# Later routing steps, a 256-column down product, and two equal groups of blocks in the last expert layer

## What was changed

Four things are changed together. The groups are batches 0 and 1 (36 blocks) and batches 2 and 3 (35 blocks). The routing of a batch is spread over a longer time: the transposes of the normalised rows stand at the end of the attention body, and logits, choice and placing come one body later, so that batch 2's logits and all after them stand behind the attention layer. GpSimd sends 30 of the 48 tiles ahead of the blocks and the other 18 one by one between the results of blocks. The down product multiplies the high part of the hidden rows with the high and the low weights in one matmul of 256 columns into two halves of a bank; ScalarE weights the first half, and VectorE adds the weighted second half. Batch 2 is brought back behind the last block, as batch 3 is.

```diff
-EARLY = BATCHES - 1
-A_BLOCKS, B_BLOCKS = 48, 23
+EARLY = BATCHES // 2
+A_BLOCKS, B_BLOCKS = 36, 35
+AHEAD = (EARLY * TILES + 2) * K3
-        WH = sb("WH", [P, W_COLS], F16)
-        WL = sb("WL", [P, W_COLS], F16)
+        W = sb("W", [P, 2, W_COLS], F16)
+        WH, WL = W[:, 0, :], W[:, 1, :]
@@ sync, after the last fetch
-            bring(2)
             for i in range(Y_RING):
                 sp.wait_ge(put[i], 16 * ((BLOCKS - 1 - i) // Y_RING + 1))
+            bring(2)
             bring(3)
@@ gpsimd
+            steps = [(q, k, t) for q in range(BATCHES) for k in range(K3) for t in range(TILES)]
+            for q, k, t in steps[:AHEAD]:
+                send(q, k, t)
             for j in range(BLOCKS):
                 give(j // UNROLL, j % UNROLL)
+                if AHEAD + j < len(steps):
+                    send(*steps[AHEAD + j])
@@ scalar, attention body of the last layer
+                    if l == 3 and b > 1:
+                        send_turn(b - 2)
                     copy(b, 0)
                     copy(b, 1)
+                    if l == 3 and b > 1:
+                        send_high(b - 2)
...
-                    if send:
-                        send_norm(b - 1)
                     query(*after)
                     copy(b, 2)
-                    if send:
-                        send_turn(b - 1)
                     copy(b, 3)
-                    if send:
-                        send_high(b - 1)
...
+                    if l == 3 and b > 1:
+                        send_exp(b - 2)
...
                     if send:
-                        send_exp(b - 1)
+                        send_norm(b - 1)
@@ tensor, attention body of the last layer
+                    if l == 3 and b > 1:
+                        pe.wait_ge(D["normed"], 3 * (b - 2) + 2)
                     turn_normal(*after)
-                    values(b, 0)
                     if l == 3 and b > 1:
                         pe.wait_ge(s["normed"], TILES * (b + r0))
-                        send_count(b - 2)
+                        send_logits(b - 2)
+                    values(b, 0)
...
-                    if send:
-                        send_turn(b - 1)
                     if left:
                         scores_next(b + 1, 0)
-                    if send:
-                        pe.wait_ge(s["normed"], TILES * (b + r0) + 1)
-                        send_logits(b - 1)
                     values(b, 2)
+                    if l == 3 and b > 1:
+                        pe.wait_ge(s["normed"], TILES * (b + r0) + 2)
+                        send_count(b - 2)
                     values(b, 3)
...
                     project(b)
+                    if send:
+                        send_turn(b - 1)
@@ tensor, down product of a block
-                    dst = pb[6 + u % 2][:, 0:P]
-                    mm(dst, ones16[0:2, :], bd2[:, bass.ds(e * P, P)], start=True, stop=False)
+                    dst = pb[6 + u % 2][:, 0:2 * P]
+                    pair = dst.rearrange("p (a d) -> p a d", a=2)
                     for c in range(4):
-                        ins = pairs(dst, (hh3[u % H_RING][:, c, :], hl3[u % H_RING][:, c, :]),
-                                    wpair(W_DOWN3 + c * P + e * 512), False, c == 3)
-                    ins.then_inc(s["dn"], 1)
+                        both = W[:, :, bass.ds(W_DOWN3 + c * P + e * 512, P)]
+                        if c < 3:
+                            mm(pair, hh3[u % H_RING][:, c, :], both, start=c == 0, stop=False)
+                        if c == 0:
+                            mm(dst[:, 0:P], ones16[0:2, :], bd2[:, bass.ds(e * P, P)], start=False, stop=False)
+                        mm(dst[:, 0:P], hl3[u % H_RING][:, c, :], both[:, 0, :], start=False, stop=False)
+                    mm(pair, hh3[u % H_RING][:, 3, :], both, start=False, stop=True).then_inc(s["dn"], 1)
@@ vector, block loop: result(i, u) is called behind split of block u + 2
+                def result(i, u):
+                    dve.wait_ge(s["part"], UNROLL * i + u + 1)
+                    stt(y3[u % Y_RING], pb[6 + u % 2][:, P:2 * P], blk[u][:, W_WEIGHT:W_WEIGHT + 1], y3[u % Y_RING],
+                        ALU.mult, ALU.add).then_inc(s["y"], 1)
@@ vector, between the attention layer and the blocks
-                send_rank(BATCHES - 2)
-                send_place(BATCHES - 2)
                 send_ln(BATCHES - 1, *range(LN3 + 1))
                 send_table(0)
+                send_logits(BATCHES - 2)
+                send_choose(BATCHES - 2)
+                send_row(0)
+                send_low(BATCHES - 2)
+                send_rank(BATCHES - 2)
+                send_place(BATCHES - 2)
                 send_logits(BATCHES - 1)
-                send_row(0)
+                send_low(BATCHES - 1)
                 send_choose(BATCHES - 1)
                 send_rank(BATCHES - 1)
                 send_place(BATCHES - 1)
```

More of the change, by code:

```diff
@@ L90 @@
 assert A_BLOCKS >= EARLY * SEQ * K3 // P + E3 - 1
-assert B_BLOCKS >= SEQ * K3 // P + E3 - 1
+assert B_BLOCKS >= (BATCHES - EARLY) * SEQ * K3 // P + E3 - 1
 LATE_ROW = EARLY * SEQ
+AHEAD = (EARLY * TILES + 2) * K3
 H_RING, Y_RING = 4, 6
@@ L261, in build @@
                 for j in range(2)]
-        ld = sems("ld", "first", "x0", "rows", "x", "att", "small", "const", "late", "bd", "fill", "pair", "stored")
+        ld = sems("ld", "first", "x0", "rows", "x", "att", "small", "const", "late", "fill", "pair", "stored")
         ld_w = [sem(f"ld_w{i}") for i in range(2)]
@@ L281, in build @@
                  "logit", "rank", "table")
-        B3 = sems("b3", "tr", "xT", "up", "act", "hh", "split", "dn", "y", "x")
+        B3 = sems("b3", "tr", "xT", "up", "act", "hh", "split", "dn", "part", "y", "x")
         got = [sem(f"got{i}") for i in range(UNROLL)]
@@ L320, in place, with sofar @@
             return (0, AT_LAST) if e == S1 - 1 else (e % 2, 0)
+        def sofar(q):
+            return 0 if q == EARLY else q
         def load(engine, g, at, n):
@@ L364, in _ @@
             sp.wait_ge(w["raw_used"], PIECES)
-            sp.dma_start(bd_row, bdown.rearrange("(o e) d -> o (e d)", o=1)).then_inc(ld["bd"], 16)
+            sp.dma_start(bd_row, bdown.rearrange("(o e) d -> o (e d)", o=1)).then_inc(ld["pair"], 16)
             sp.wait_ge(pre["const"], CONSTS + 3)
-            sp.dma_start(bd2[1:2, :], bd_low).then_inc(ld["bd"], 16)
+            sp.dma_start(bd2[1:2, :], bd_low).then_inc(ld["pair"], 16)
             def fetch(j):
@@ L373, in fetch @@
                     sp.wait_ge(D["table"], (TABLE_STEPS + 1) * (g + 1))
-                    sp.wait_ge(D[f"scat{g}"], 16 * TILES * K3 * (1 if g else EARLY))
+                    sp.wait_ge(D[f"scat{g}"], 16 * TILES * K3 * (BATCHES - EARLY if g else EARLY))
                 if j >= UNROLL:
@@ L464, in _ @@
             pool.wait_ge(A[2]["x"], BATCHES + ROUND0[2])
-            pool.wait_ge(ld["bd"], 16)
+            pool.wait_ge(ld["pair"], 32)
             nc.gpsimd.tensor_tensor(bd_row, bd_row, scale64[0:1, :].to_broadcast([1, E3 * P]), ALU.mult)
@@ L478, in _, with send @@
             pool.drain()
[L479 to L488, removed]
+            def send(q, k, t):
+                if (k, t) == (0, 0):
+                    pool.wait_ge(D["placed"], PLACE_STEPS * (q + 1))
+                at = t * K3 + k
+                nc.gpsimd.indirect_dma_start(
+                    sent, bass.IndirectOffsetOnAxis(didx[:, q, at:at + 1], 0), pay_f[q][:, k, t, :], None,
+                    bounds_check=E3 * ROWS - 1, oob_is_err=False).then_inc(D[f"scat{q // EARLY}"], 16)
+            steps = [(q, k, t) for q in range(BATCHES) for k in range(K3) for t in range(TILES)]
+            for q, k, t in steps[:AHEAD]:
+                send(q, k, t)
             def give(i, u):
@@ L613, in send_norm @@
                     act.wait_ge(D["turned"], 2 * q - 1)
-                    act.wait_ge(D["placed"], PLACE_STEPS * (q - 1) + 3)
+                    act.wait_ge(D["placed"], PLACE_STEPS * (q - 1) + 1)
                 for t in range(TILES):
@@ L621, in send_turn @@
                 act.wait_ge(D["turned"], 2 * q + 1)
-                A_(xnT3, pb[7][:, :], ACT.Copy).then_inc(D["normed"], 1)
+                A_(xnT3, pb[6][:, :], ACT.Copy).then_inc(D["normed"], 1)
             def send_high(q):
@@ L740, in result @@
                     A_(y3[u % Y_RING], pb[6 + u % 2][:, 0:P], ACT.Identity, scale=blk[u][:, W_WEIGHT:W_WEIGHT + 1])\
-                        .then_inc(s["y"], 1)
+                        .then_inc(s["part"], 1)
                 def body(i, n, first=False):
@@ L748, in body @@
                         result(i, u, first and u < Y_RING)
+                send_turn(BATCHES - 2)
+                send_high(BATCHES - 2)
+                send_exp(BATCHES - 2)
                 send_norm(BATCHES - 1)
@@ L1010, in send_turn @@
                 for t in range(TILES):
```

(60 more changed lines are left out.)

## The computation

```python
xn = layernorm(x)                        # 2048 rows of 128
logits = xn @ Wg                         # 12 experts
top, idx = top_k(logits, 3)
w = softmax(top)                         # 3 weights a row
for k in range(3):                       # hidden 512
    h = gelu(xn @ Wup[idx[:, k]] + bup[idx[:, k]])
    x = x + w[:, k] * (h @ Wdown[idx[:, k]] + bdown[idx[:, k]])
```

## Baseline

| | |
|---|---|
| measured, median of 3 | 865.09 us (862.44 to 865.2) |
| profiled execution | 863.73 us, span 861.9 us |
| PE busy | 678.8 us (79%) |
| DVE busy | 645.0 us (75%) |
| ACT busy, POOL busy | 406.6 us (47%), 274.4 us (32%) |
| last attention layer, 565 to 640 us | PE granted clock 0.80, 0.74, 0.60 in three stretches |
| between attention and blocks, 640 to 665 us | PE busy 5.18 us, DVE 19.24 us, clock 0.50 |
| blocks, 671 to 842 us | PE busy 161.86 us, DVE 92.76, ACT 95.81, POOL 68.45, clock 0.94 |
| indirect DMA of one block's result on POOL | 993 ns |

### Its profile

One profiled execution on the slowest core, in us unless ns is written; L12 is line 12 of the kernel. 1 busy time (PEld: TensorE's weight loads), 2 busy tenths in 40 slices (PEclk: granted clock), 3 DMA queues, 4 the chain that ended last, 5 costly groups with the idle time before them and its releaser, 6 DMA issues.

```text
span 861.9 us, 17864 instructions
## 1 busy us (share of the span) xinstructions
PE 678.8 (79%) x5005; PEld 451.6 (52%) x5006; DVE 645.0 (75%) x2209; ACT 406.6 (47%) x933; POOL 274.4 (32%) x294
## 2 busy tenths in 40 slices
PE   4599777768888788886998488886743999999993
PEld 3367433345554445444466145564542776777772
DVE  5898799987879797999787988777646545545564
ACT  1367434224575756554343256643221655555552
POOL 2222100300565656555000300000467533333432
PEclk9799799966999999998799799988655899999997
DMA  4032100000110101116950000000112212111413
GB/s 146 10 92 65 37 19 18 19 0 1 38 29 29 34 27 37 29 37 187 276 154 1 1 1 0 1 1 3 36 44 64 75 49 55 45 49 34 124 31 120
DMA packets 44375, 43.49 MB, mean 50 GB/s; under 512 B 7143, under 2 KB 42094, under 8 KB 44310
## 3 DMA queue, kind: packets, MB, share of 16 engines
q1 hardware_dynamic: 40470, 36.34, 15.9%
q0 software_dynamic: 3808, 6.36, 2.2%
q10 hardware_dynamic: 32, 0.00, 0.0%
HBM read 22.43 MB, written 21.74 MB: 51 GB/s over the span
## 4 chain that ended last, share of the span: by engine, by line
PE 43%; DVE 36%; issue 10%; ACT 7%; DMA 2%; DVEq 1%; SPq 1%; POOL 1%; ACTq 0%; POOLq 0%
PE pb L824 8%; PE pb L825 6%; PE pb L826 5%; PE pb L894 4%; PE pb L913 3%; DVE o L1693 3%; DVE xn L1370 3%; DVE big L1907 2%; DVE o L1868 2%; PE pb L904 2%; PE pb L1254 2%; PE pb L1271 2%; DVE tmp_x L1365 2%; PE pb L873 1%; PE pb L1198 1%
## 5 line engine op out<-in xcount | busy, mean ns | idle before, releaser
L824 PE MATMUL pb<-WH,hh 128*128 (+2 forms) x636 | 144.3, 248 | 43.3 <-POOL hl L458 28.7
L825 PE MATMUL pb<-WH,hl 128*128 (+2 forms) x636 | 142.0, 243 | 0.0
L826 PE MATMUL pb<-WL,hh 128*128 (+2 forms) x636 | 142.0, 243 | 0.0
L458 POOL TENSOR_TENSOR hl<-big,hh 128x512 f16<-128x512 f32 x72 | 83.4, 1179 | 125.2 <-ACT hh L698 125.2
L732 ACT ACTIVATE big<-pb,col 128x128 f32<-128x128 f32 x284 | 81.1, 369 | 73.7 <-DVE hl L1971 37.0
L824 PEld LDWEIGHTS pb<-WH,hh 128*128 128x128 f16 x636 | 63.9, 101 | 83.2 <-POOL hl L458 22.5
L493 POOL DMA_INDIRECT made<-hl,big x71 | 70.5, 993 | 105.6 <-ACT hl L740 101.8
L1969 DVE CAST hh<-big 128x512 f16<-128x512 f32 x71 | 30.8, 434 | 78.5 <-ACT big L732 78.4
L440 POOL TENSOR_TENSOR WL<-stage,WH 128x384 f16<-128x384 f32 x56 | 52.1, 933 | 116.4 <-ACT stage L510 116.4
L698 ACT ACTIVATE hh<-big 128x512 f16<-128x512 f32 x72 | 44.2, 630 | 61.1 <-DVE big L1907 61.1
L826 PEld LDWEIGHTS pb<-WL,hh 128*128 128x128 f16 x636 | 64.5, 101 | 8.9 <-issue 1.1
(11 more groups left out here) (289 smaller groups left out, 1648.2 us busy)
## 6 DMA issues: line engine op xcount, KB each, us to landing
sent<-row SPq DMA_DIRECT2D x12, 1040.0 KB, 16.4
stage<-moe_w SPq DMA_DIRECT2D x56, 192.0 KB, 2.4
big<-sent SPq DMA_DIRECT2D x71, 65.0 KB, 2.0
kbd<-made SPq DMA_DIRECT2D x4, 768.0 KB, 4.8
made<-hl,big POOLq DMA_INDIRECT x71
out<-X SPq DMA_DIRECT2D x4, 256.0 KB, 5.2
X<-x SPq DMA_DIRECT2D x1, 768.0 KB, 9.1
aw<-attw SPq DMA_DIRECT2D x1, 704.0 KB, 7.7
```

The source lines that it names most:

```text
L458: nc.gpsimd.tensor_tensor(hl[:, j, at + c, :], big[:, j, at + c, :], hh[:, j, at + c, :], ALU.subtract).then_inc(s["split"], 1)
L824: mm(dst, sh, mh, start=start, stop=False)
L825: mm(dst, sl, mh, start=False, stop=False)
L826: return mm(dst, sh, ml, start=False, stop=stop)
```

## Timing with the edit

The kernel now needs 2.5% less time.

The kernel after takes 841.26 us (median of 4, 839.9 to 843.5) against 863.77 us for the kernel before on the same chip (859.93 to 865.2): a ratio of 0.9749 with a 95% interval of 0.9708 to 0.979, so 22.5 us less. The profiled execution has a span of 838.1 us, against 861.9 us.

What follows compares the result with a forecast made beforehand. It took PE and DVE to bound the attention layer, DVE's routing chain the blocks' start, PE the block loop. Sum: 865 - 11 + 4 - 10 + 3 = 851 us; range 838 to 863 us, 8 times in 10.

Steps and rivals of the forecast that it cites:

- Attention layer: Last attention layer: TensorE's 16.1 us of waits for ScalarE's normalised rows mostly go, partly becoming new waits; 11 us less.
- Between attention and the first block: Last attention add to first block's transposes, 25.6 us: batch 2's choice (2.4 us), logits and both tables move in; 4 us more.
- Block loop: Down product in the blocks: fewer matmuls and weight loads shrink its 0.40 us of gaps; 0.14 us from each of 71, 10 us.
- VectorE's added operation: Block loop: an estimated 0.3 us on top of about 1.3 us busy a block, so it stays off the path.
- GpSimd's pairs of DMAs: First 18 blocks: two indirect DMAs, about 2.6 us with the pauses, are soaked up by six result buffers.
- The end: Behind the last block: two reads of made, not one of 4.83 us, overlapping in part; 3 us more.
- The way to a slower kernel: VectorE's result step and GpSimd's paired DMAs close a loop with TensorE; block pitch grows 0.15 us, giving 880 us.

## Review

### Why the prediction was right, and which term was mis-sized

The time is mainly two gains. The larger is the attention layer: 89.8 us became 72.6 us, mainly because TensorE no longer waits in the middle of a body for the router's normalised rows (16.1 us of waits before, 2.7 us after). With the old order of the routing steps and everything else of the change kept, the layer took 89.9 us, the wait was 16.0 us, and the kernel 852.25 us against 841.26 us. The second is the block loop: 175.4 us became 162.1 us, and the 256-column down product alone gives just that (162.1 us, kernel 849.6 us). The regrouping alone gave 862.4 us against 862.08 us, that is nothing.

Point by point, in the order of the sum:

- **Attention layer, forecast 11 us less: measured 17.2 us less.** The mechanism was right, the term was mis-sized, and it is most of the difference between 851 and 841 us. The forecast took the 16.1 us of waits and deducted new ones. That part came to 8.3 us, less than forecast: new waits did come (7.2 us for VectorE's counts), and in the three bodies that route TensorE's idle time fell from 19.7 to 11.4 us. Two terms were missing from the sum. The router's matmuls in these bodies added 7.8 us of TensorE's time before and 3.5 us after, as part of them now stands behind the layer: 4.3 us. And the same 210 matmul records of the attention kept it busy for 46.1 us before and 41.5 us after: 4.6 us, with a granted clock of 0.71 over the three bodies before and 0.80 after. The clock is a mean of stretches at 2.4 GHz (1.0) and at 1.2 GHz (0.5). About 3 us of the 4.6 us need not come from the change: in three other kernels with the old order of the routing steps the same matmuls took 42.5 to 43.1 us and the layer 86.8 to 87.0 us. In this part of the 17.2 us there is luck.
- **Between attention and the first block, forecast 4 us more: right.** With the old order of the steps and the rest of the change kept this stretch is 31.8 us, in the kernel after 35.4 us, so 3.6 us more; against the kernel before it is 2.9 us more. Batch 2's choice, 2.5 us, stands there in the chain. The 2.4 us that the forecast gave it were read from batch 3's choice in the kernel before, which is the same work.
- **Block loop, forecast 10 us less: about right (13.3 us), but for a reason only half seen.** The forecast said that the same 1664 columns are streamed and that only the gaps, 0.40 us of 1.09 us, can shrink, and it put the gaps down to the number of matmuls and weight loads. The number is not what costs. From the last matmul of the up product to the next transposes, the down product took 1.29 us before and 1.10 us in the 256-column form (medians), about 0.2 us less, and 71 times that is 14 us. With constant weight addresses it took 0.99 us in the form of 13 matmuls and 0.99 us in the form of 256 columns, and the kernel with 13 matmuls took 834.55 us. The gaps come from register operations on TensorE's own queue, 46 or 32 ns each, that work out where the expert's weights lie. By the counts in the block loop the old form has 9 for a down product, the wide form 5, and they cost about 0.3 and 0.1 us. So the gain of the wide form is that address work holds up its matmuls less. Whether that is due to the fewer operations alone or also to the longer matmuls, behind which more of them can hide, was not separated. The granted clock over the loop rose from 0.94 to 0.98, but with the old product and the later routing a round of 12 blocks took 31.3 us at 0.94 and 31.2 us at 1.00, so it adds little.
- **VectorE's added operation stays off the path: right, and only just.** It takes 0.344 us a block (forecast 0.3 us), and TensorE waits 3.1 us in the whole loop for VectorE's copies. When the wide product had constant addresses, this wait grew to 11.6 us, and the loop took 157.6 us against 147.8 us with 13 matmuls and constant addresses.
- **GpSimd's pairs of DMAs are soaked up: right.** With them and the 256-column product the loop was 162.2 us, without them 162.1 us.
- **The end, forecast 3 us more: the size was right** (2.7 us, and 2.0 us when the groups alone were changed), **the cause was not.** The forecast put it down to a second read of `made` that overlaps the first in part. The read took 4.85 us, as before (4.83 us). VectorE's adds behind it took 4.48 us, as there are six now, against 2.28 us for three before. That the number came out is luck.

The way to a slower kernel, a loop closed over VectorE and GpSimd, did not occur here; the run of the wide product at constant addresses shows that the VectorE half of it lies one step away.

On the distance of matmuls, the Trainium skill ("TensorE: Matmul & The Clock Gate", section Back-to-back issue gap) gives 56 ns for an isolated matmul of 128 columns at the high clock, and about 81 ns in a stream where each has its own weight load. The constant-address run shows 0.05 to 0.06 us in just such a stream. The measurement decides: 0.056 us at the median, so the loads cost next to nothing beside the columns here. For control instructions, the Trainium skill ("Perfetto Trace Analysis", section Sequencer Loop) says that the sequencer reads the next instruction, pushes it into a queue if it is one for the engine, and starts executing it itself, in microcode, if it is a control instruction. The operations of 46 and 32 ns ahead of the late matmuls agree.

The parts do not add up exactly. Spreading the routing gave 11 us with the wide product (852.25 to 841.26 us) but 7 us with the old one (862.4 to 855.41 us). In the latter pair the two weight tiles were also joined, and the loop took 179.1 us instead of 173.5 us. The low weights' addresses take a 46 ns operation there instead of one of 32 ns, eight times a block, which comes to 0.11 us a block and, for 71 blocks, 8 us by this estimate. The up and the down product each got 0.06 us longer at the median, which fits; why the loop grew by 5.6 us only is open.

### What to carry to other kernels

Where an engine's program order mixes a side task with the main work, look at the wait in the middle of the body, and not at the side task's own busy time: starting each step one body after its input is ready took 14 to 17 us off the layer here, and 11 us off the kernel, as part of the work came back behind the layer. In loops that pick weights by a register, count the address operations on TensorE's queue between matmuls before counting columns or weight loads: with constant addresses in the down product, which leave the choice of the expert's down weights out, the kernel became 28.8 us shorter (863.35 to 834.55 us). The wide matmul got less than half of that (862.08 to 849.6 us), at the price of a VectorE step that is nearly on the path.

### What the runs showed of the hardware that was not expected

- Register operations on TensorE's queue take 46 ns (fused) and 32 ns (plain) and are not all hidden behind matmuls. From the last matmul of the up product to the next transposes, a down product of 13 matmuls took 1.29 us with 9 of them and 0.99 us with none, one of 9 matmuls (four of 256 columns) 1.10 us with 5 and 0.99 us with none.
- Two weight tiles joined into one turned the 32 ns operations for the addresses of the low weights into ones of 46 ns. The up and the down product got 0.06 us longer each, and the loop with the old product went from 173.5 to 179.1 us (the later kernel had the later routing too).
- The same order of attention steps took 89.8 us in some executions and 86.8 us in others. TensorE's idle time was nearly the same (19.7 and 20.2 us), and the same 210 matmul records kept it busy for 46.1 us at a granted clock of 0.71 and for 43.1 us at 0.73, so a stretch with idle gaps can differ by 3 us by where the clock is low.
- In the stream with constant addresses, where matmuls of 128 columns followed each other at 0.056 us, the bias matmul, whose operands have two rows, started 0.15 us behind the one before it and the next one 0.16 us behind it.
